# Gate/up products of three experts in whole float32, and the second modulation's columns computed in four strips late in a transformer block on eight NeuronCores

## The chip, the cores and the metric

The kernel runs on all 8 NeuronCores of one Trainium2 chip. The time is device microseconds (us) of the slowest core. The cores don't talk to each other: each holds all keys and values, and computes 128 of the 1024 output rows. Engine names: PE is TensorE (PEld its weight load), DVE is VectorE, ACT is ScalarE, POOL is GpSimd, SP is SyncE, which issues the DMAs.

## The reference, cut to what matters

```python
mod = (_silu(L0_c) @ L0_wmod).reshape(1, 6, 1, -1)
sa, ca, ga, sb, cb, gb = (mod[:, i] for i in range(6))
...
h = _layernorm(x) * (1 + ca) + sa
x = x + ga * attention(h)                  # 16 query heads of 16, 4 key/value heads
h = _layernorm(x) * (1 + cb) + sb          # the second modulation: sb, cb
logits = h @ router_weight.T + router_bias # top 2 of 8, softmax over the two
gate_up = einsum('th,ehj->etj', h, gate_up_proj) + gate_up_proj_bias
gate, up = min(gate_up[..., ::2], 7), clip(gate_up[..., 1::2], -7, 7)
act = (up + 1.0) * gate * sigmoid(1.702 * gate)
out = einsum('te,eth->th', scores, einsum('eti,eih->eth', act, down_proj) + down_proj_bias)
x = x + gb * out
```

T is 1024 and D is 256. Each of the 8 experts has a 256x512 gate/up matrix and a 256x256 down matrix. Every expert is computed for every row.

## The kernel before, in words

Every engine runs one program written out by hand, in order, and waits on semaphores. A contraction over 256 is two chunks of 128 (C is 2).

**Gate/up in three parts.** A float32 matmul is expensive on PE, so each expert's gate/up product is split. `gu_high` is the weight rounded to float32r (a copy on ACT for parts 0 to 7, on DVE for parts 8 to 15, one part being one chunk of one expert, 128x512), `gu_low` the rest (a subtraction on POOL, L369). The rows are split likewise into `h2_high` and `h2_low`. `gate_up(e)` then adds six float32r matmuls of 512 columns to the bias in its bank: high by high (L1104) and high by low (L1105) for both chunks, then low by high (L1109) for both. Where the copies stand is given by `HIGH_AT` (ACT) and `HIGH_AT_DVE` (DVE, after its maxima). The low parts of experts 3 to 7 lie in the buffers of the queries and keys, so that POOL waits until these are free.

**Attention.** The 16 query heads stand in four groups u of four. For each head PE computes two halves of scores (`half_scores`, L933) into three PSUM banks, and DVE takes their maxima in the order of the heads (`half_max`, L678). When a group's maxima are there, DVE splits them into a shift (`split_shift`, L710 to L715), PE transposes the queries with the shift in them (`shift_rows`, L952, into bank 7), and ACT copies them out (`shifted_queries`, L479). Then come eight score products for the group (`unit_scores`, L965, three banks of their own), eight exponentials on ACT (L488), and two products with the values (`values`, L981). The latter are strips: float32 matmuls with 32 stationary columns, one of four heads in each 32-column strip of the array. `attention_out` (ACT, L496) copies the group's result, `head_rows` ("norm", L989) transposes it, `normalise_heads` (DVE, L687 and L689) divides, and `attention_rows` ("attnT", L994) and `attention_columns` (DVE, L695) turn two groups back.

The order on PE is the table `BETWEEN`: after the scores of step n+1 it runs the steps listed for n. "shift", "norm" and "attnT" (and "scale" before the change) all use bank 7. `misc_free_before(what)` makes each of them wait until every earlier one in the table's order has been taken out of the bank. DVE does `normalise_heads(0)` behind the maxima of head 13. Group 0 is gone through in two parts of two heads each.

**The second modulation.** `mod_b_scales` (step "scale", in the first entry of `BETWEEN`) makes four columns, shift and scale in two chunks, as eight float32 products with one moving column each (16 records at L837), and DVE copies them out (L729, L730).

**The end.** After the last values PE does `project_out(0)`, `head_rows(3)`, `attention_rows(1)` and `project_out(1)` (L1007). DVE and POOL then compute the layer norm, PE transposes, ACT and DVE modulate into `h2T`, PE computes the logits (L1090), then `gate_up` of experts 0 to 5. After that, for each expert, come its activation's transposes (L1120), its down product (L1129, float32) and, at the first two, `gate_up` of experts 6 and 7.

**DMAs.** SP issues all of them in order. The two halves of the down weights go last: experts 0 to 3 into `w_mod_b` once the gates' products are done, experts 4 to 7 into the buffer of the first gate/up pair.

Of the kernel before, what the change touches and what calls it, by code (L numbers as in the profile page):

```python
# [8 lines left out]
F32 = mybir.dt.float32  # L9
# [67 lines left out]
def adaln_block(nc, first, x, wmod_a, wmod_b, wqkv, rows, wout, rwt, bgu, bdown, wgu, wdown, out):  # L77

    with ExitStack() as ctx:
# [34 lines left out]
        gu_high = sb("gu_high", [P, EXPERTS, C, 2 * INNER], F32R)  # L114
        gu_low_own = sb("gu_low_own", [P, GU_LOW_FIRST, C, 2 * INNER], F32R)

        down_raw = [w_mod_b[:, :, :].rearrange("p c (e n) -> p (c e) n", e=2), gu_first[:, :].rearrange("p (e n) -> p e n", e=4)]

        def w_down(e):
# [10 lines left out]
        scale_b = sb("scale_b", [P, C])  # L130
        gates_raw = sb("gates_raw", [P, 2, D])
# [52 lines left out]
        size = C * 2 * INNER  # L184
        later = [queries[:, i * size:(i + 1) * size] for i in range(EXPERTS - GU_LOW_FIRST - 1)] + [keys[:, T:T + size]]
        gu_low = [gu_low_own[:, e, :, :] for e in range(GU_LOW_FIRST)] + [m.rearrange("p (c n) -> p c n", c=C) for m in later]

# [22 lines left out]
        tanh_c, silu_step, silu_ready, mod_a_full, mod_a_ready, mod_b_ready = map(  # L210
            sem, ("tanh_c", "silu_step", "silu_ready", "mod_a_full", "mod_a_ready", "mod_b_ready"))
# [28 lines left out]
        MISC += [step for unit in BETWEEN.values() for steps in unit for step in steps if step[0] in ("shift", "scale", "norm", "attnT")]  # L240
# [24 lines left out]
        def _(sp):  # L265
# [46 lines left out]
        def _(pool):  # L312
# [41 lines left out]
            def gu_low_part(i):  # L354

                e, c = divmod(i, C)
# [5 lines left out]
                g = i - GU_LOW_FIRST * C  # L362
                if 0 <= g < G:
                    pool.wait_ge(max_full, HALVES * HPG * (g + 1))
                if G <= g < 2 * G:
                    pool.wait_ge(score_full, score_step(g - G + 1, 0, 0 if g - G else 1))
                if g == 2 * G:
                    pool.wait_ge(score_full, score_step(G, 0, 0))
                nc.gpsimd.tensor_tensor(gu_low[e][:, c, :], w_gu[e // 2][:, e % 2, c, :], gu_high[:, e, c, :].bitcast(F32),  # L369
                                        ALU.subtract).then_inc(gu_lo, 1)  # L370
# [3 lines left out]

# [20 lines left out]

            for i in range(GU_HIGH_FIRST, EXPERTS * C):
                gu_low_part(i)
# [4 lines left out]
        def _(act):  # L402
# [95 lines left out]
            def gu_high_part(i):  # L498

                e, c = divmod(i, C)  # L500
                act.wait_ge(gu_in[e // 2], 16)
                nc.scalar.copy(gu_high[:, e, c, :], w_gu[e // 2][:, e % 2, c, :]).then_inc(gu_hi, 1)  # L502
# [17 lines left out]
            attention_out(G - 1)  # L520

# [5 lines left out]
            act.wait_ge(mod_b_ready, 1)  # L527
            act.wait_ge(misc_free, misc_count(("scale",)))
# [45 lines left out]
        def _(dve):  # L574
# [122 lines left out]
            def gu_high_part(i):  # L697
                e, c = divmod(i, C)
                dve.wait_ge(gu_in[e // 2], 16)
                nc.vector.tensor_copy(gu_high[:, e, c, :], w_gu[e // 2][:, e % 2, c, :]).then_inc(gu_hi_dve, 1)  # L700
# [18 lines left out]
            for n in range(H):  # L719
                if n >= HALF_FIRST:  # L720
                    half_max(n, 0)
                half_max(n, 1)
                if n == HPG // 2 - 1:
                    split_shift(1, 0, 0)
                if n % HPG == HPG - 1:
                    split_shift(n // HPG + 2, n // HPG, 1)
                if n == HPG - 1:
                    dve.wait_ge(misc_full, misc_count(("scale",)))
                    nc.vector.tensor_copy(shift_b[:, :], ps[:, 7, 0:C]).then_inc(mod_b_ready, 1)  # L729
                    nc.vector.tensor_scalar(scale_b[:, :], ps[:, 7, C:2 * C], 1.0, None, ALU.add).then_inc(misc_free, 1)  # L730
                if n == 3 * HPG + 1:
                    normalise_heads(0)
# [11 lines left out]
            attention_columns(1)  # L744

# [9 lines left out]
            dve.wait_ge(mod_b_ready, 1)  # L755
# [77 lines left out]
        def _(pe):  # L833
# [32 lines left out]

            def mod_b_column(i):

                pe.wait_ge(mod_b_in, 16)
                return columns(ps[:, 7, i:i + 1], w_mod_b, D + i * P)  # L870
# [138 lines left out]
            def mod_b_scales():  # L1009
                misc_free_before(("scale",))  # L1010
                for i in range(2 * C):
                    last = mod_b_column(i)
                last.then_inc(misc_full, 1)

            def gate_chunk(b, c):
# [28 lines left out]
                     "gate": gate_chunk, "scale": mod_b_scales, "residual": residual}  # L1044
# [11 lines left out]
            keep_warm(2, 1)  # L1056
            attention_rows(1)
            keep_warm(2, 1)
# [16 lines left out]
            for e in range(GU_AHEAD - 1):  # L1075
                gate_up_bias(e)
            keep_warm(2, 4)
# [16 lines left out]
            def gate_up(e):  # L1094
# [8 lines left out]
                for c in range(C):  # L1103
                    nc.tensor.matmul(ps[:, bank, :], h2_high[:, c, :], gu_high[:, e, c, :], start=False, stop=False)  # L1104
                    nc.tensor.matmul(ps[:, bank, :], h2_high[:, c, :], gu_low[e][:, c, :], start=False, stop=False)  # L1105
                if e == 0:
                    pe.wait_ge(h2_lo, 1)
                for c in range(C):
                    last = nc.tensor.matmul(ps[:, bank, :], h2_low[:, c, :], gu_high[:, e, c, :], start=False, stop=(c == C - 1))  # L1109
# [93 lines left out]
```

## Time and profile before

| | |
|---|---|
| median of 3 runs | 92.0 us (91.97 to 92.02) |
| profiled execution, its own time | 92.22 us |
| its span on the slowest core (5) | 89.7 us |
| spans of the eight cores | 88.6 to 89.7 us |
| mean granted PE clock | 1.000 on all cores |
| PE, DVE, ACT, POOL busy | 82.5, 60.5, 48.5, 42.8 us |

The span runs from the first to the last instruction of the core; 2.5 us of the profiled execution's time lie around it. A busy PE is not a PE at its peak, since its matmuls overlap. A float32 matmul stands in the trace as two records (x2), a float32r matmul and a transpose as one.

### The profile page before, as it was taken

What the parts mean: (1) busy time and instruction counts of PE and PEld (TensorE: products, weight loads), DVE (VectorE), ACT (ScalarE), POOL (GpSimd) and SP (SyncE); (2) the same over time, 40 slices, a digit from 0 to 9 for tenths busy, and PEclk for the clock granted to TensorE, in tenths of its full rate; (3) what the DMA queues carried; (4) which work ended last, traced back from release to release, by engine and by line L of the source; (5) the groups of instructions that cost most, each with busy time, mean ns of one, the idle gap of its engine ahead of it and who ended that gap; (6) DMA issues with size and microseconds to landing.
All of it is one profiled execution on the core that took longest, in us unless ns stands there. A gap on an engine that the chain in (4) does not pass through costs nothing.

```text
span 89.7 us, 1932 instructions; the slowest of 8 cores (88.6 to 89.7 us)
## 1 busy us (share of the span) xinstructions
PE 82.5 (92%) x677; PEld 67.6 (75%) x677; DVE 60.5 (67%) x166; ACT 48.5 (54%) x114; POOL 42.8 (48%) x46
## 2 busy tenths in 40 slices
PE   5999997998979999999999999969999999999980
PEld 5999996977858987777676648747787776788850
DVE  0523877398898599969988997784584992347210
ACT  5000159495686599988659988611235514437310
POOL 7920526000099948999999889897200000000000
DMA  1899999999999400698000000000000000000001
GB/s 45 68 199 364 277 203 283 353 290 362 332 296 321 157 18 0 230 354 336 22 0 0 0 7 0 0 4 7 0 0 0 0 0 0 0 4 0 0 0 58
DMA packets 2649, 10.30 MB, mean 115 GB/s; under 512 B 440, under 2 KB 704, under 8 KB 1744
## 3 DMA queue, kind: packets, MB, share of 16 engines
q1 hardware_dynamic: 2640, 10.18, 37.7%
q8 instruction: 5, 0.08, 0.4%
q14 instruction: 4, 0.03, 0.1%
HBM read 10.05 MB, written 0.13 MB: 114 GB/s over the span
## 4 chain that ended last, share of the span: by engine, by line
PE 58%; DMA 12%; DVE 10%; ACT 9%; SPq 5%; issue 2%; ACTq 0%
DMA rows_all<-in_rows 12%; PE ps L965 8%; PE ps L1129 8%; PE ps L981 7%; PE ps L933 5%; PE ps L1104 4%; PE ps L1109 4%; PE ps L1105 4%; DVE neg_half L678 4%; SPq L267 4%; DVE gu_high L700 3%; ACT probs L488 3%; PE ps L882 2%; PE ps L1120 2%; PE ps L1072 2%
## 5 line engine op out<-in xcount | busy, mean ns | idle before, releaser
L678 DVE TENSOR_REDUCE neg_half<-ps 128x1 f32<-128x512 f32 x32 | 20.4, 684 | 2.6 <-PE ps L933 2.5
L488 ACT ACTIVATE probs<-ps 128x512 f32<-128x512 f32 (+1 forms) x40 | 18.7, 526 | 3.7 <-PE ps L965 3.1
L965 PE MATMUL ps<-queries,keys 128*128 128x512 f32 (+1 forms) x40 | 13.9, 410 | 0.4 <-ACT probs L488 0.4
L843 PE MATMUL ps<-warm 128*128 128x128 f32 x82 | 12.9, 322 | 1.0 <-DVE warm L613 1.0
L843 PEld LDWEIGHTS ps<-warm 128*128 128x128 f32 x82 | 12.4, 237 | 1.1 <-DVE warm L613 1.0
L933 PE MATMUL ps<-keys,queries 128*128 128x512 f32 x32 | 11.5, 422 | 0.4 <-ACT queries L448 0.4
L369 POOL TENSOR_TENSOR queries<-early,gu_high 128x512 fp32r<-128x512 f32 x8 | 10.8, 1376 | 1.1 <-DVE gu_high L700 1.1
L965 PEld LDWEIGHTS ps<-queries,keys 128*128 128x128 f32 x40 | 7.3, 189 | 3.7 <-ACT probs L488 2.0
L981 PE MATMUL ps<-probs,v_op 128*32 128x128 f32 x256 | 8.4, 275 | 0.0
L981 PEld LDWEIGHTS ps<-probs,v_op 128*32 128x32 f32 x256 | 6.6, 109 | 1.6 <-issue 1.1
L700 DVE CAST gu_high<-early 128x512 fp32r<-128x512 f32 x8 | 7.4, 970 | 0.0
L552 ACT COPY probs<-ps 128x256 f32<-128x256 f32 x8 | 3.0, 372 | 8.0 <-PE ps L1120 7.9
L327 POOL TENSOR_TENSOR rstd<-var_eps,minus_half 128x2 f32<-128x2 f32 (+1 forms) x5 | 3.7, 735 | 7.6 <-DVE var_eps L584 7.6
L806 DVE SCALAR_TENSOR_TENSOR probs<-probs,ps 128x256 f32<-128x256 f32 x8 | 3.3, 417 | 5.5 <-ACT probs L545 5.5
L933 PEld LDWEIGHTS ps<-keys,queries 128*128 128x128 f32 x32 | 5.8, 188 | 1.4 <-DVE keys L671 0.6
L412 ACT ACTIVATE early<-x_sb,minus_mean,rstd 128x256 f32<-128x256 f32 x4 | 2.3, 603 | 8.1 <-DVE minus_mean L601 8.1
L1104 PE MATMUL ps<-gu_high,keys 128*128 128x512 f32 x16 | 6.5, 405 | 0.0
L369 POOL TENSOR_TENSOR gu_low_own<-gu_first,gu_high 128x512 fp32r<-128x512 f32 x4 | 5.1, 1282 | 1.6 <-ACT gu_high L502 1.5
L337 POOL TENSOR_SCALAR b_gu_raw<-b_gu_raw 40x256 f32<-40x256 f32 x1 | 0.9, 855 | 9.2 <-PE ps L933 9.2
L577 DVE BATCH_NORM_STATS2 stats<-x_sb 128x6 f32<-128x256 f32 x8 | 3.0, 415 | 3.3 <-DMA x_sb<-in_x 3.3
L1109 PE MATMUL ps<-gu_high,keys 128*128 128x512 f32 x16 | 5.0, 396 | 0.0
L882 PE MATMUL ps<-w_qkv,early 128*128 128x128 f32 x32 | 4.1, 281 | 0.7 <-DMA w_qkv<-in_wqkv 0.6
(144 smaller groups left out, 166.5 us busy)
## 6 DMA issues: line engine op xcount, KB each, us to landing
early<-in_wgu SPq DMA_DIRECT2D x3, 1024.0 KB, 9.4
x_sb<-in_x SPq DMA_DIRECT2D x4, 256.0 KB, 7.8
w_mod_b<-in_wmod_b SPq DMA_DIRECT2D x1, 1024.0 KB, 11.7
gu_first<-in_wgu SPq DMA_DIRECT2D x1, 1024.0 KB, 14.6
w_mod_b<-in_wdown SPq DMA_DIRECT2D x1, 1024.0 KB, 6.2
gu_first<-in_wdown SPq DMA_DIRECT2D x1, 1024.0 KB, 7.9
w_mod_a<-in_wmod_a SPq DMA_DIRECT2D x1, 512.0 KB, 8.1
w_qkv<-in_wqkv SPq DMA_DIRECT2D x1, 384.0 KB, 9.8
```

What stands on the lines that cost most here:

```text
L369: nc.gpsimd.tensor_tensor(gu_low[e][:, c, :], w_gu[e // 2][:, e % 2, c, :], gu_high[:, e, c, :].bitcast(F32), ALU.subtract).then_inc(gu_lo, 1)
L488: nc.scalar.activation(probs[:, quad % PROB_BUFS, kt % 4, cols], ps[:, MAX_BANKS + n % SCORE_BANKS, cols], ACT.Exp, scale=1.0 / HD).then_i ...
L678: nc.vector.tensor_reduce(neg_half[:, n, half:half + 1], ps[:, at % MAX_BANKS, :], AXIS_X, ALU.max, negate=True).then_inc(max_done, 1)
L700: nc.vector.tensor_copy(gu_high[:, e, c, :], w_gu[e // 2][:, e % 2, c, :]).then_inc(gu_hi_dve, 1)
L843: nc.tensor.matmul(ps[:, bank, 0:P], warm[:, :], warm[:, :], start=True, stop=True)
L882: last = nc.tensor.matmul(ps[:, 4 + half, at:at + 2 * KV], hT[:, c, t * P:(t + 1) * P], w_qkv[:, c, D:QKV], start=(c == 0), stop=(c == C - 1))
L933: nc.tensor.matmul(ps[:, at % MAX_BANKS, :], q_max[:, g, i, :], k_op[:, g // 2, half * BLK:(half + 1) * BLK], start=True, stop=True).then_ ...
L965: nc.tensor.matmul(ps[:, MAX_BANKS + n % SCORE_BANKS, cols], k_op[:, u // 2, kt * P:(kt + 1) * P], q_exp[:, u, heads, :].rearrange("p i t ...
L981: last = nc.tensor.matmul(ps[i * VW:(i + 1) * VW, 6, 0:P], v_op[:, kt, u, :], probs[:, quad % PROB_BUFS, j, i * P:(i + 1) * P], start=(kt ...
L1104: nc.tensor.matmul(ps[:, bank, :], h2_high[:, c, :], gu_high[:, e, c, :], start=False, stop=False)
L1109: last = nc.tensor.matmul(ps[:, bank, :], h2_low[:, c, :], gu_high[:, e, c, :], start=False, stop=(c == C - 1))
L1129: last = nc.tensor.matmul(ps[:, 0, 0:D], actT[:, e % 2, c, :], w_down(e)[:, c, :], start=False, stop=(e == EXPERTS - 1 and c == IC - 1))
```

## The change

Experts 0, 6 and 7 (`WHOLE`) multiply `h2T` with the raw gate/up weights in float32, two matmuls of 512 columns each; they have no high and low parts. For the other five the split stays: 10 parts instead of 16, of which ACT copies 8 and DVE 2, and POOL subtracts 10. The low parts have a buffer of their own, so POOL's waits for queries and keys are gone. `HIGH_AT` puts ACT's copies at later steps.

`mod_b_scales` and its two DVE copies are gone from the first group. In their place `modulation_strips` stands behind `head_rows(3)`: eight float32 matmuls of 128 moving columns with 32 stationary ones, two for each strip of bank 2. ACT copies the bank out, `modulation_columns` transposes it back into bank 2, and DVE takes the columns with a stride. Two single `keep_warm` matmuls are removed, and the down weights of experts 0 to 3 are loaded only once the strips are done; those of experts 4 to 7 go first, into a buffer of their own.

In `BETWEEN`, several steps move.

```diff
 BETWEEN = {
-    (0, 0): ((("scale",),), (("head", 4),), (("gate", 0, 1),), (("head", 5),), (("shift", 0, 1), ("gate", 1, 0)), (),
+    (0, 0): ((), (("head", 4),), (("gate", 0, 1),), (("head", 5),), (("shift", 0, 1), ("gate", 1, 0)), (),
              (("head", 6),), (("gate", 1, 1),)),
-    (0, 1): ((("head", 7),), (), (), (("head", 8),), (), (("shift", 1, 1), ("head", 9)), (("values", 0),), (("head", 10),)),
-    (1, 1): ((), (), (("head", 11), ("values", 1)), (("head", 12),), (("shift", 2, 1), ("head", 13), ("norm", 0)), (),
-             (("head", 14), ("values", 2)), ()),
-    (2, 1): ((("head", 15),), (), (("values", 3),), (), (("shift", 3, 1),), (), (("norm", 1), ("values", 4)), ()),
-    (3, 1): ((), (), (("values", 5),), (("residual",),), (("norm", 2),), (), (("attnT", 0), ("values", 6)), ()),
+    (0, 1): ((("head", 7),), (), (), (("head", 8),), (("head", 9),), (), (("shift", 1, 1), ("values", 0),), (("head", 10),)),
+    (1, 1): ((), (), (("head", 11), ("values", 1)), (("head", 12),), (("norm", 0), ("head", 13)), (),
+             (("shift", 2, 1), ("values", 2), ("head", 14)), ()),
+    (2, 1): ((("head", 15),), (), (("values", 3), ("shift", 3, 1)), (), (), (), (("norm", 1), ("values", 4)), ()),
+    (3, 1): ((), (), (("values", 5),), (), (("residual",), ("norm", 2),), (), (("attnT", 0), ("values", 6)), ()),
 }
-GU_LOW_FIRST = 3
+WHOLE = (0, 6, 7)
+SPLIT = tuple(e for e in range(8) if e not in WHOLE)
-GU_HIGH_FIRST = 4
+GU_HIGH_FIRST = 2
-HIGH_AT = {(0, 0, 0): (1,), (0, 0, 4): (2,), (0, 0, 7): (3,), (0, 1, 1): (4,), (0, 1, 4): (5,),
-           (0, 1, 5): (6,), (1, 1, 0): (7,)}
-HIGH_AT_DVE = ((8, 9), (10, 11, 12), (13, 14, 15))
+HIGH_AT = {(0, 0, 4): (1,), (0, 1, 1): (2,), (0, 1, 5): (3,), (1, 1, 0): (4,), (1, 1, 2): (5,), (1, 1, 5): (6,), (2, 1, 1): (7,)}
+HIGH_AT_DVE = ((8,), (9,), ())
...
-            for i in range(2):
+            for i in (1, 0):
                 if i == 0:
                     sp.wait_ge(gates_full, 2 * C)
-                else:
-                    sp.wait_ge(gu_lo, 2 * C)
+                    sp.wait_ge(mod_b_full, 1)
                 sp.dma_start(down_raw[i], wdown[:, i * n:(i + 1) * n, :]).then_inc(down_in[i], 16)
...
             attention_out(G - 1)
+            act.wait_ge(mod_b_full, 1)
+            nc.scalar.copy(mod_b_rows[:, :], ps[:, 2, 0:P]).then_inc(mod_b_copied, 1)
...
-                if n == HPG - 1:
-                    dve.wait_ge(misc_full, misc_count(("scale",)))
-                    nc.vector.tensor_copy(shift_b[:, :], ps[:, 7, 0:C]).then_inc(mod_b_ready, 1)
-                    nc.vector.tensor_scalar(scale_b[:, :], ps[:, 7, C:2 * C], 1.0, None, ALU.add).then_inc(misc_free, 1)
...
             attention_columns(1)
+            dve.wait_ge(mod_b_full, 2)
+            nc.vector.tensor_copy(shift_b[:, :], ps[:, 2, 0:2 * VW:VW]).then_inc(mod_b_ready, 1)
+            nc.vector.tensor_scalar(scale_b[:, :], ps[:, 2, 2 * VW:4 * VW:VW], 1.0, None, ALU.add).then_inc(mod_b_ready, 1)
...
+            def modulation_strips():
+                pe.wait_ge(max_done, HALVES * H)
                 for i in range(2 * C):
-                    last = mod_b_column(i)
-                last.then_inc(misc_full, 1)
+                    for c in range(C):
+                        last = nc.tensor.matmul(ps[i * VW:(i + 1) * VW, 2, 0:P], silu_rep[:, c, 0:VW],
+                                                w_mod_b[:, c, D + i * P:D + (i + 1) * P], start=(c == 0), stop=(c == C - 1))
+                last.then_inc(mod_b_full, 1)
+
+            def modulation_columns():
+                pe.wait_ge(mod_b_copied, 1)
+                nc.tensor.transpose(ps[:, 2, 0:P], mod_b_rows[:, :], ident).then_inc(mod_b_full, 1)
...
             head_rows(G - 1)
-            keep_warm(2, 1)
+            modulation_strips()
             attention_rows(1)
-            keep_warm(2, 1)
+            modulation_columns()
             project_out(1).then_inc(proj_full, 1)
...
-                pe.wait_ge(gu_lo, (e + 1) * C)
-                if e == 0:
+                if e in WHOLE:
+                    pe.wait_ge(gu_in[e // 2], 16)
+                    for c in range(C):
+                        last = nc.tensor.matmul(ps[:, bank, :], h2T[:, c, :], w_gu[e // 2][:, e % 2, c, :], start=False,
+                                                stop=(c == C - 1))
+                else:
...
```

## Rows read from the trace of the kernel before

**Rows 1.** The page: busy time of each engine, share of the span, instructions.

```profile
PE 82.5 (92%) x677; PEld 67.6 (75%) x677; DVE 60.5 (67%) x166; ACT 48.5 (54%) x114; POOL 42.8 (48%) x46
```

**Rows 2.** Chain that ended last, first group: start, duration, what.

```profile
28.70 1.68 PE ps L837 x16
...
31.18 0.43 PE ps L1020 x2
...
32.16 0.50 ACT gu_high L502
```

**Rows 3.** Timeline, DVE from the first group's shift on: start, duration, instruction, idle before.

```profile
29.41 0.16 DVE L715 TENSOR_REDUCE qx<-max_parts 128x2 f32<-128x4 f32 x1
...
30.87 5.09 DVE L678 TENSOR_REDUCE neg_half<-ps 128x1 f32<-128x512 f32 x8 [0.23 <-PE ps L933]
...
35.99 0.16 DVE L710 TENSOR_REDUCE max_parts<-neg_half 128x4 f32<-128x8 f32 x1
...
36.33 2.51 DVE L678 TENSOR_REDUCE neg_half<-ps 128x1 f32<-128x512 f32 x4
...
39.58 2.48 DVE L678 TENSOR_REDUCE neg_half<-ps 128x1 f32<-128x512 f32 x4 [0.73 <-PE ps L933]
...
45.08 0.17 DVE L687 RECIPROCAL rden<-ps 128x4 f32<-128x4 f32 x1
...
45.29 0.22 DVE L689 TENSOR_TENSOR attn<-ps,rden 128x64 f32<-128x64 f32 x1
...
45.43 1.28 DVE L678 TENSOR_REDUCE neg_half<-ps 128x1 f32<-128x512 f32 x2
```

**Rows 4.** Timeline, PE, ACT and DVE in the second and third group.

```profile
39.14 0.63 PE L933 MATMUL ps<-keys,queries 128*128 128x512 f32 x2
...
42.95 0.60 PE L952 MATMUL ps<-first_sb,qx 128*128 128x128 f32 x4
...
46.41 0.73 PE L965 MATMUL ps<-queries,keys 128*128 128x512 f32 x2
...
46.95 2.07 ACT L488 ACTIVATE probs<-ps 128x512 f32<-128x512 f32 x4 [1.04 <-PE ps L965]
...
48.99 0.16 DVE L715 TENSOR_REDUCE qx<-max_parts 128x4 f32<-128x8 f32 x1
...
49.60 0.60 PE L952 MATMUL ps<-first_sb,qx 128*128 128x128 f32 x4
...
50.24 0.59 ACT L479 CAST queries<-ps 128x512 fp32r<-128x512 f32 x1
...
52.68 2.07 ACT L488 ACTIVATE probs<-ps 128x512 f32<-128x512 f32 x4 [0.38 <-PE ps L965]
```

**Rows 5.** Chain that ended last, end of the attention.

```profile
51.21 1.01 PE ps L981 x32
...
57.15 2.83 DVE gu_high L700 x3
59.98 0.10 DVE rden L687
...
60.48 0.31 PE ps L994
...
61.16 0.70 PE ps L1007 x2
```

**Rows 6.** Timeline, `head_rows` of the last group.

```profile
59.27 0.30 PE L989 MATMUL ps<-first_sb,attn_raw 128*128 128x128 f32 x1
```

**Rows 7.** Chain that ended last, gate/up and down products.

```profile
68.47 0.23 PE ps L1104
...
69.41 0.47 PE ps L1109 x2
...
78.88 0.86 PE ps L1129 x4
```

**Rows 8.** Windows, PE alone: stretch, PE busy (records), granted clock, DMA share, GB/s.

```profile
59.50:60.50 1.00, 0.32 (x4) 1.00 0.00 0
```

More of the change, by code:

```diff
@@ L112, in adaln_block @@
         kx = early[:, 2 * pair_size:3 * pair_size].bitcast(F32R).rearrange("p (t g b d) -> p t g b d", t=KT, g=G, b=4)
-        gu_high = sb("gu_high", [P, EXPERTS, C, 2 * INNER], F32R)
-        gu_low_own = sb("gu_low_own", [P, GU_LOW_FIRST, C, 2 * INNER], F32R)
-        down_raw = [w_mod_b[:, :, :].rearrange("p c (e n) -> p (c e) n", e=2), gu_first[:, :].rearrange("p (e n) -> p e n", e=4)]
+        gu_high = sb("gu_high", [P, len(SPLIT), C, 2 * INNER], F32R)
+        gu_low = sb("gu_low", [P, len(SPLIT), C, 2 * INNER], F32R)
+        down_last = sb("down_last", [P, EXPERTS // 2, IC * D])
+        down_raw = [w_mod_b[:, :, :].rearrange("p c (e n) -> p (c e) n", e=2), down_last[:, :, :]]
         def w_down(e):
@@ L183, in adaln_block @@
         h2_high, h2_low = (keys[:, i * D:(i + 1) * D].rearrange("p (c t) -> p c t", c=C) for i in range(2))
-        size = C * 2 * INNER
-        later = [queries[:, i * size:(i + 1) * size] for i in range(EXPERTS - GU_LOW_FIRST - 1)] + [keys[:, T:T + size]]
-        gu_low = [gu_low_own[:, e, :, :] for e in range(GU_LOW_FIRST)] + [m.rearrange("p (c n) -> p c n", c=C) for m in later]
         x_biased, out_bias, x1 = (x_sb[:, t, :] for t in (1, 2, 3))
@@ L239, in adaln_block @@
         MISC = [("shift", 0, 0)]
-        MISC += [step for unit in BETWEEN.values() for steps in unit for step in steps if step[0] in ("shift", "scale", "norm", "attnT")]
+        MISC += [step for unit in BETWEEN.values() for steps in unit for step in steps if step[0] in ("shift", "norm", "attnT")]
         MISC += [("norm", G - 1), ("attnT", 1)]
@@ L360, in gu_low_part @@
                     pool.wait_ge(gu_hi_dve, i - GU_HIGH_ACT + 1)
[L362 to L369, printed above, removed]
+                nc.gpsimd.tensor_tensor(gu_low[:, k, c, :], w_gu[e // 2][:, e % 2, c, :], gu_high[:, k, c, :].bitcast(F32),
                                         ALU.subtract).then_inc(gu_lo, 1)
@@ L394, in _ @@
             nc.gpsimd.tensor_tensor(x_biased[:, :], x_sb[:, 0, :], out_bias[:, :], ALU.add).then_inc(x_biased_ready, 1)
-            for i in range(GU_HIGH_FIRST, EXPERTS * C):
+            for i in range(GU_HIGH_FIRST, len(SPLIT) * C):
                 gu_low_part(i)
@@ L498, in gu_high_part @@
             def gu_high_part(i):
-                e, c = divmod(i, C)
+                k, c = divmod(i, C)
+                e = SPLIT[k]
                 act.wait_ge(gu_in[e // 2], 16)
-                nc.scalar.copy(gu_high[:, e, c, :], w_gu[e // 2][:, e % 2, c, :]).then_inc(gu_hi, 1)
+                nc.scalar.copy(gu_high[:, k, c, :], w_gu[e // 2][:, e % 2, c, :]).then_inc(gu_hi, 1)
             shifted_queries(0, 0)
@@ L524, in _ @@
             nc.scalar.copy(x1[:, :], ps[:, 0, 0:D]).then_inc(x1_ready, 1)
-            act.wait_ge(mod_b_ready, 1)
-            act.wait_ge(misc_free, misc_count(("scale",)))
+            act.wait_ge(mod_b_ready, 2)
             act.wait_ge(xT_full, HALVES + 1)
@@ L1043, in _ @@
             steps = {"head": head_scores, "values": values, "shift": shift_rows, "norm": head_rows, "attnT": attention_rows,
-                     "gate": gate_chunk, "scale": mod_b_scales, "residual": residual}
+                     "gate": gate_chunk, "residual": residual}
             order = [(u, kt, part) for u, part in BETWEEN for kt in range(KT)]
@@ L1097, in gate_up @@
                     gate_up_bias(e)
-                pe.wait_ge(gu_lo, (e + 1) * C)
-                if e == 0:
+                if e in WHOLE:
[4 more added lines that the diff above has]
+                else:
+                    k = SPLIT.index(e)
+                    pe.wait_ge(gu_lo, (k + 1) * C)
                     pe.wait_ge(h2_hi_act, 1)
                     pe.wait_ge(h2_hi_dve, 1)
[L1103 to L1106, printed above, removed]
+                    for c in range(C):
+                        nc.tensor.matmul(ps[:, bank, :], h2_high[:, c, :], gu_high[:, k, c, :], start=False, stop=False)
+                        nc.tensor.matmul(ps[:, bank, :], h2_high[:, c, :], gu_low[:, k, c, :], start=False, stop=False)
                     pe.wait_ge(h2_lo, 1)
-                for c in range(C):
-                    last = nc.tensor.matmul(ps[:, bank, :], h2_low[:, c, :], gu_high[:, e, c, :], start=False, stop=(c == C - 1))
+                    for c in range(C):
+                        last = nc.tensor.matmul(ps[:, bank, :], h2_low[:, c, :], gu_high[:, k, c, :], start=False,
+                                                stop=(c == C - 1))
                 last.then_inc(gu_full, 1)
```

22 lines of the change are left out of this document (11 added, 11 removed).

## The prediction

> **What bounds the kernel now.** I read four views, in this order. The page's busy times come first: PE leads with 92%, but DVE, ACT and POOL are each busy for about half of the span or more, so that the average alone doesn't say who sets the end [rows 1]. The chain of waits does: read in order of time it is PE nearly throughout the experts, from the first float32r gate/up product to the last down product, without a gap [rows 7]. There a microsecond of PE work is a microsecond of the kernel. In the attention the chain changes hands: PE with the "scale" products [rows 2], ACT with exponentials and weight copies, PE again, and at the end DVE with three weight copies ahead of the last normalisation [rows 5]. The timeline of DVE then shows how dense the maxima stand: 0.63 us from one to the next (5.09 less the 0.68 of one, over 7), with gaps only where PE is late [rows 3]. The timeline of PE and ACT gives the delays between engines [rows 4]. So the change has to be followed in three stretches.
>
> **1. Experts, PE in whole float32.** A split expert is six float32r matmuls of 512 columns: four at 0.23 us and the pair of L1109 at 0.47, which is 1.40 us [rows 7]. No row shows a float32 product of 512 columns. The nearest is the down product: two float32 matmuls of 256 columns are four records and 0.86 us, so two of 512 columns are 1.72 us [rows 7]; the gates' product, 0.43 us for one of 256, says the same [rows 2]. Each whole expert costs 0.32 us more, three cost **+0.96**. Could something hide this? The products begin right behind the logits as before, since PE gets to them only when `h2T` is there; that h2_high isn't needed gains nothing, as PE stood at no wait for it. The activation's transposes and the down products follow without a gap [rows 7], and ACT and DVE run ahead of PE there. Nothing covers the 0.96. Bounds: +0.9 to +1.1.
>
> **2. The first group gains.** "scale" held PE for 1.68 us [rows 2], and DVE, whose shift of the group ended at 29.57, began head 4 only at 30.87 [rows 3]. Now head 4's scores are there by 29.3 and DVE begins at 29.5: 1.37 earlier. ACT has three weight copies fewer in this group (0.50 each [rows 2]), so it isn't the limit any more; DVE is. Eight maxima (5.04) and one split (0.34, from 35.99 to 36.33) bring DVE to head 8 at 34.9 instead of 36.33 [rows 3]. The second half of head 9 waits for a bank that head 8's first maximum frees, at 35.6. Behind it on PE stand, in order, that half (0.23), two 256-column scores (0.23), four transposes (0.43), the values (1.01), a score (0.23) and only then head 10: 37.8. DVE gets it 0.44 later, as at 39.14 and 39.58 [rows 3, 4]: 38.2 instead of 39.58. Here the kernel is 1.35 us ahead.
>
> **3. The second group loses it again.** Before, `shift(2,1)` stood ahead of `norm(0)` in the table and needed only the maxima of heads 8 to 11. Now it stands behind it, and by `misc_free_before` it waits until DVE has done `normalise_heads(0)`, which DVE does behind the maxima of head 13. From 38.2 DVE needs four maxima (2.52), a split (0.34), four maxima (2.52) and the normalisation (0.43, as from 45.08 to 45.51 [rows 3]): 44.0. PE, with its scores done at about 42.6, stands idle for some 1.4 us, and starts the shift at 44.05; before it was at 42.95 [rows 4]. Queued behind it on PE are the values and head 14, and behind these the next group's first score. The shift takes 0.6 from a standing start (0.43 in a full queue), the values 1.01 [rows 4, 5], so head 14 starts at 45.65 and DVE, idle since 44.05, gets it at 46.1, against 45.43 before [rows 3]. The first exponential of the third group comes at 46.6 (46.95 before, [rows 4]).
>
> Four maxima and a split (2.95) put the third shift's DVE part to 49.05 (49.15 before, the row at 48.99 and its 0.16 [rows 4]). ACT's copy comes 0.64 behind PE's start, as from 49.60 to 50.24 [rows 4]: at 49.7. But ACT now has that copy behind three exponentials instead of five: it has done these, with a weight copy among them, by 48.7, and stands idle for 1.0 us. Behind the copy it has five exponentials to do (2.6) and the group's small copy (0.2, an estimate from the 0.50 of one four times as wide [rows 2]), where before there were three. PE's last two scores wait for banks that these exponentials free, until 51.55, then come the transpose of norm(1) and the values (1.1), and the fourth group's first score at 52.9. Its exponential is at 53.4, where it was at 52.68 [rows 4]. So at that point the kernel is **0.75 behind**, after having been 1.35 ahead. The fourth group has the same order of work in all that matters and passes this on: the residual's 0.43 moves one step, within a stretch where PE waits for ACT.
>
> Bounds of this term. If DVE stood without any gap from 29.5 on, norm(0) would be done at 43.2 and all that follows 0.8 earlier: the fourth group would start at -0.05. On the other side, PE falling behind once more by one values step gives +1.1. I take +0.75, since DVE's gap before head 10 was 0.73 in the row where PE had the same order [rows 3].
>
> **4. The join before the layer norm.** The times here count from `head_rows(3)`, at 59.27 before [rows 6]. Its result is out 0.33 later; DVE was busy with weight copies until 59.98 [rows 5]. Without these DVE starts 0.3 earlier, and the attention's transpose could come at 0.88 instead of 1.21 (60.48). But the strips now stand ahead of it on PE. Bounds from the row of the values: 32 records in 1.01 us [rows 5], so 16 are 0.5 if they overlap as well as there; if none overlaps, 16 records at 0.107 (a quarter of 0.43 for half the columns [rows 2]) are 1.7. In the values two successive records share a strip, here four do, so I take 0.9. They end at 1.0, and with the delay of 0.2 that I allow for the change of tile size (the score behind the values took 0.54 from 46.41 to its exponential at 46.95, against 0.44 for the one ahead of a maximum [rows 3, 4]) the transpose comes at 1.2: as before. ACT's copy of the strips and their transposition lie beside DVE's copy of the attention's columns, where PE stood idle before (60.48 to 61.16 [rows 5]); DVE's two small copies lie beside `project_out(1)`, 0.70 [rows 5]. If the strips take 0.5, this term is -0.3; at 1.7 it is +0.9. I take **0.0**.
>
> The Trainium skill ("TensorE: Matmul & The Clock Gate", section "The mechanism") says that matmuls run beside each other when they sit in different tiles of the array, and yet finish strictly in order. By that rule alone four records in one strip would go one after another and only the change of strip overlap, 13 lengths of 0.107 or 1.4 us as an estimate, and the term would be +0.5.
>
> **What else moves at no cost.** POOL has six low parts fewer and no waits for queries; the variance's power was never held by it. ACT's weight copies in the second group fall into its idle time ahead of the shift; the one in the third group is counted. The down weights of experts 0 to 3 are now issued behind the strips, at about 61, and the first down product (78.88 before [rows 7]) needs them some 18 us later; the other half comes earlier. If that load were late, it would cost its full delay.
>
> **Sum.** 92.22 of the profiled execution + 0.75 + 0.0 + 0.96 = 93.93. That execution was 0.22 over the median of the runs, so the forecast against the median of 92.0 is **93.7 us**, its own range 93.2 to 94.2.
>
> **The rivals.**
> - *The forecast (50%)*: slower by 1.7.
> - *The middle comes out even (27%)*: DVE's maxima stand without gaps, the wait for norm(0) is 0.8 shorter, and only PE's float32 work is left, with a join between -0.3 and 0.0: 92.6 to 93.0. For it: DVE is nearly dense already. Against: PE has the values ahead of head 10.
> - *The strips go one by one (10%)*: the join costs 0.5 to 0.9: 94.2 to 94.6. For it is their order, against it the 0.032 us per record in the values [rows 5].
> - *The front's gain survives (9%)*: the shift of group 2 isn't held up. The 1.35 us then pass through all groups: 92.0 - 1.35 + 0.96 = 91.6, and with quick strips 91.3. From this shift to the fourth group's first score my count is 8.85 us, so the change becomes a gain if the shift starts before 42.4, that is if norm(0) is done 1.6 us sooner than I work out. Against it: even a DVE without gaps isn't done before 43.2.
> - *The parts cancel (4%)*: within 0.2 us of 92.0, which is about what a measurement of this kernel can tell from no change (0.2%).
>
> Should PE's clock fall in the new idle stretch, it would be worse than the range. The trace speaks against it: in a microsecond in which PE was busy for 0.32, the granted clock stayed at 1.00 [rows 8].
>
> The cases above give faster 9%, same 4%, slower 87%. The range 92.4 to 94.5 leaves out the faster and the equal ones and the worst of the strips, some 17%.
>
> **What the profile afterwards would show.** Right: no L837 for `w_mod_b` and DVE's head 4 at 29.5; DVE idle and PE idle ahead of the second group's shift, at about 42.6 to 44.0, released by norm(0); ACT idle some 1 us ahead of the third group's copy; the strips within 1 us and project_out(1) about 0.75 later than before; 1.72 us for each of experts 0, 6 and 7, and PE without gaps after the logits. Wrong: if the shift's wait is under 0.5 us, the middle is even; if strips show 0.107 us each, the join is the loss; if the stretch from the logits to the end isn't longer by about 1 us, PE wasn't the bound there.

## The result, and the profile after it

The changed kernel takes 93.95 us (median of 4 runs, 93.88 to 95.48), the kernel before 92.01; the ratio is 1.020, with a 95% interval from 1.017 to 1.024. The forecast was 93.7. This and all ratios below are made without the runs in which a die was disturbed, which lie some per cent higher.

The busy times of the page tell nothing of it: PE and ACT have about as much work as before [rows 1], DVE and POOL less.

```profile
PE 83.1 (90%) x668; PEld 64.4 (70%) x668; DVE 54.1 (59%) x160; ACT 48.8 (53%) x115; POOL 34.5 (38%) x40
```

The timeline of the changed kernel does (start, duration, instruction, idle before and what ended it). First the front and the second group:

```profile
27.60 1.29 DVE L670 TENSOR_REDUCE neg_half<-ps 128x1 f32<-128x512 f32 x2 [0.29 <-PE ps L920]
...
29.25 5.06 DVE L670 TENSOR_REDUCE neg_half<-ps 128x1 f32<-128x512 f32 x8
...
38.38 2.48 DVE L670 TENSOR_REDUCE neg_half<-ps 128x1 f32<-128x512 f32 x4 [1.22 <-PE ps L920]
...
43.89 0.17 DVE L679 RECIPROCAL rden<-ps 128x4 f32<-128x4 f32 x1
44.09 0.22 DVE L681 TENSOR_TENSOR attn<-ps,rden 128x64 f32<-128x64 f32 x1
44.37 0.42 PEld L939 LDWEIGHTS ps<-first_sb,qx 128*128 128x128 f32 x4 [1.55 <-DVE attn L681]
44.37 0.66 PE L939 MATMUL ps<-first_sb,qx 128*128 128x128 f32 x4 [1.11 <-DVE attn L681]
...
45.06 0.59 ACT L469 CAST queries<-ps 128x512 fp32r<-128x512 f32 x1 [1.40 <-PE ps L939]
...
46.51 2.48 DVE L670 TENSOR_REDUCE neg_half<-ps 128x1 f32<-128x512 f32 x4 [2.19 <-PE ps L920]
```

Head 4's maxima start at 29.25 instead of 30.87 [rows 3]; 0.23 of this is only that the core got to head 3 earlier. Then the second shift, `shift(2,1)` (L939), waits for DVE's division of norm(0), L681: PE's matmuls stand for 1.11 us and its weight loads for 1.55. Behind it ACT stands for 1.40 and DVE, whose next work is head 14, for 2.19. Then the third group:

```profile
49.29 0.16 DVE L708 TENSOR_REDUCE qx<-max_parts 128x4 f32<-128x8 f32 x1
...
49.60 0.63 PE L939 MATMUL ps<-first_sb,qx 128*128 128x128 f32 x4 [0.32 <-DVE qx L708]
...
50.26 0.59 ACT L469 CAST queries<-ps 128x512 fp32r<-128x512 f32 x1 [1.20 <-PE ps L939]
...
51.40 0.50 PE L952 MATMUL ps<-queries,keys 128*128 128x512 f32 x1 [0.70 <-ACT probs L478]
...
54.16 2.07 ACT L478 ACTIVATE probs<-ps 128x512 f32<-128x512 f32 x4 [0.68 <-PE ps L952]
```

The third shift, `shift(3,1)`, starts at 49.60, exactly where it did before, and ACT's copy at 50.26 against 50.24 [rows 4]. Still the fourth group's first exponential comes at 54.16 instead of 52.68: more of the group's exponentials stand behind that copy. Last, the chain that ended last, at the join and in the experts (start, duration, what):

```profile
60.90 0.15 PE ps L976
61.05 0.67 PE ps L1001 x16
61.72 0.02 issue
61.74 0.28 ACT mod_b_rows L513
62.02 0.04 issue
62.06 0.33 PE ps L1007
62.39 0.67 PE ps L994 x2
...
66.75 1.82 PE ps L1097 x4
...
76.35 1.72 PE ps L1097 x4
```

The 16 records of the strips take 0.67 us, and they fill most of PE's time until the attention's transpose is due. The chain leads through them and through ACT's copy, but only just: in the timeline `project_out` starts at 62.36, 0.05 behind the end of DVE's copy of the attention's columns (62.02 to 62.31), while PE's transposition of the strips (62.06, 0.33) ends at about the same time. At most the strips tie there with the attention's own path. `head_rows(3)` (at 60.75 in the timeline) to the last `project_out` is 1.6 us, before it was 1.9 (59.27 to 61.16 [rows 5, 6]). A whole expert takes 1.72 us (1.82 the first, right behind the logits).

**How the kernels are compared.** Up to head 3's maxima PE and DVE have the same work in all programs. When they get there (27.4 to 28.8 us in these profiles) differs by more than 1 us between the cores of one execution as well, for the most part with the landing of the first DMAs. The table counts from DVE's first maximum of head 3: to the first exponential of the fourth group (after the middle), to the layer norm's statistics (after the join), and to the last multiplication on DVE (the end). All columns are us from each run's timeline; in brackets the difference from the kernel before. On the eight cores of one execution these counts agree within 0.2 us, so that the differences are steady; but each program was traced once or twice.

| kernel | head 3 at | fourth group | statistics | end | ratio of times (95%) |
|---|---|---|---|---|---|
| before | 27.83 | 24.85 | 34.07 | 59.31 | |
| changed | 27.60 | 26.56 (+1.71) | 35.50 (+1.43) | 61.68 (+2.37) | 1.020 (1.017 to 1.024) |
| e1 shift(2,1) back | 28.04 | 25.10 (+0.25) | 34.02 (-0.05) | 60.20 (+0.89) | 1.008 (1.003 to 1.013) |
| e2 shift(3,1) back | 27.57 | 25.27 (+0.42) | 34.20 (+0.13) | 60.37 (+1.06) | 1.008 (1.003 to 1.012) |
| e3 table back | 27.85 | 23.49 (-1.36) | 32.42 (-1.65) | 58.62 (-0.69) | 0.985 (0.978 to 0.992) |
| e4 table only | 28.82 | 27.94 (+3.09) | 36.88 (+2.81) | 62.12 (+2.81) | 1.030 (1.023 to 1.038) |
| e5 strips only | 28.11 | 23.43 (-1.42) | 32.62 (-1.45) | 57.83 (-1.48) | 0.976 (0.968 to 0.985) |
| e6 experts only | 27.72 | 24.78 (-0.07) | 33.72 (-0.35) | 59.91 (+0.60) | 1.001 (0.996 to 1.006) |
| e8 one whole expert | 27.87 | 23.39 (-1.46) | 32.33 (-1.74) | 57.86 (-1.45) | 0.982 (0.972 to 0.991) |
| e9 strips, ACT's copies late | 27.92 | 23.33 (-1.52) | 34.33 (+0.26) | 59.57 (+0.26) | 0.998 (0.993 to 1.003) |
| e10 head 10 early | 27.37 | 24.40 (-0.45) | 33.32 (-0.75) | 58.85 (-0.46) | 0.991 (0.987 to 0.994) |

The changed kernel's +2.37 against its profiled execution: it reached head 3 0.23 earlier, and 2.1 us lay around its span instead of 2.5. That leaves about 93.9, as measured, against 92.22. The second of these is no accident of one execution: in the runs of the five kernels with three whole experts 2.0 to 2.3 us lie around the span, in those of the kernel before 1.7 to 3.0, with a median of 2.5. No row shows why. It is one reason why most ratios of times lie below what the trace gives (1.94 us in the medians here, 2.37 in the trace).

### The profile page after: what moved, and what is told of

The parts are those of the page before. It is cut to its first block, busy times and chain, and to the rows that moved or that the text cites. A ratio compares the mean times of both kernels' runs of the same rounds, so it can differ in the third digit from the quotient of the medians.

```text
span 91.8 us, 1898 instructions; the slowest of 8 cores (90.6 to 91.8 us)
## 1 busy us (share of the span) xinstructions
PE 83.1 (90%) x668; PEld 64.4 (70%) x668; DVE 54.1 (59%) x160; ACT 48.8 (53%) x115; POOL 34.5 (38%) x40
## 4 chain that ended last, share of the span: by engine, by line
PE 57%; DVE 15%; DMA 11%; SPq 6%; ACT 4%; issue 3%; ACTq 0%
DVE neg_half L670 12%; DMA rows_all<-in_rows 11%; PE ps L968 8%; PE ps L1130 8%; PE ps L952 6%; PE ps L1097 6%; PE ps L920 5%; SPq L267 4%; PE ps L939 3%; PE ps L1109 3%; PE ps L1106 3%; PE ps L1105 3%; PE ps L869 2%; PE ps L1121 2%; PE ps L1066 2%
## 5 line engine op out<-in xcount | busy, mean ns | idle before, releaser
L952 PE MATMUL ps<-queries,keys 128*128 128x512 f32 (+1 forms) x40 | 13.3, 396 | 1.2 <-ACT probs L478 1.1
L920 PE MATMUL ps<-keys,queries 128*128 128x512 f32 x32 | 12.6, 435 | 1.0 <-ACT queries L438 0.4
L835 PE MATMUL ps<-warm 128*128 128x128 f32 x78 | 12.0, 323 | 1.0 <-DVE warm L605 1.0
L835 PEld LDWEIGHTS ps<-warm 128*128 128x128 f32 x78 | 11.7, 237 | 1.1 <-DVE warm L605 1.0
L360 POOL TENSOR_TENSOR gu_low<-early,gu_high 128x512 fp32r<-128x512 f32 x8 | 10.2, 1302 | 1.4 <-DVE gu_high L693 1.4
L952 PEld LDWEIGHTS ps<-queries,keys 128*128 128x128 f32 x40 | 7.2, 188 | 4.7 <-ACT probs L478 3.3
L968 PE MATMUL ps<-probs,v_op 128*32 128x128 f32 x256 | 8.4, 275 | 0.0
L920 PEld LDWEIGHTS ps<-keys,queries 128*128 128x128 f32 x32 | 5.8, 188 | 3.3 <-issue 2.3
L968 PEld LDWEIGHTS ps<-probs,v_op 128*32 128x32 f32 x256 | 6.6, 109 | 1.6 <-ACT probs L478 0.8
L679 DVE RECIPROCAL rden<-ps 128x4 f32<-128x4 f32 x4 | 0.7, 180 | 7.7 <-PE ps L976 7.7
L532 ACT ACTIVATE probs<-ps 128x256 f32<-128x256 f32 x8 | 3.1, 387 | 3.1 <-PE ps L1109 1.9
L939 PE MATMUL ps<-first_sb,qx 128*128 128x128 f32 x16 | 2.7, 279 | 2.1 <-DVE attn L681 1.1
L869 PEld LDWEIGHTS ps<-w_qkv,early 128*128 128x128 f32 x32 | 3.7, 191 | 1.1 <-ACT early L418 0.6
L469 ACT CAST queries<-ps 128x512 fp32r<-128x512 f32 (+1 forms) x5 | 2.5, 501 | 3.7 <-PE ps L939 3.7
```

What stands on the lines that cost most here:

```text
L360: nc.gpsimd.tensor_tensor(gu_low[:, k, c, :], w_gu[e // 2][:, e % 2, c, :], gu_high[:, k, c, :].bitcast(F32), ALU.subtract).then_inc(gu_lo, 1)
L835: nc.tensor.matmul(ps[:, bank, 0:P], warm[:, :], warm[:, :], start=True, stop=True)
L869: last = nc.tensor.matmul(ps[:, 4 + half, at:at + 2 * KV], hT[:, c, t * P:(t + 1) * P], w_qkv[:, c, D:QKV], start=(c == 0), stop=(c == C - 1))
L920: nc.tensor.matmul(ps[:, at % MAX_BANKS, :], q_max[:, g, i, :], k_op[:, g // 2, half * BLK:(half + 1) * BLK], start=True, stop=True).then_ ...
L939: last = nc.tensor.transpose(ps[:, 7, i * P:(i + 1) * P], qx[:, u, i, :].bitcast(F32), ident)
L952: nc.tensor.matmul(ps[:, MAX_BANKS + n % SCORE_BANKS, cols], k_op[:, u // 2, kt * P:(kt + 1) * P], q_exp[:, u, heads, :].rearrange("p i t ...
```

## The experiments

**e1: the second shift back in its place.**

```diff
-    (1, 1): ((), (), (("head", 11), ("values", 1)), (("head", 12),), (("norm", 0), ("head", 13)), (),
-             (("shift", 2, 1), ("values", 2), ("head", 14)), ()),
+    (1, 1): ((), (), (("head", 11), ("values", 1)), (("head", 12),), (("shift", 2, 1), ("head", 13), ("norm", 0)), (),
+             (("head", 14), ("values", 2)), ()),
```

> The changed kernel with one row of the table restored: in the second group shift(2,1) stands ahead of norm(0) again, and head 14 ahead of values(2). If the late shift is what lost the front's gain: the shift starts at about 41.5 us instead of 44.4, DVE's gap of 2.2 us ahead of head 14 goes, the first exponential of the fourth group comes some 2 us earlier than in the changed kernel (at about 52), and the time is 91.6 to 92.2 us. Rival, the loss in the middle has another source (order of PE, weight copies of ACT): above 93.0 us.

Measured: 1.008, that is about 92.7, above the 91.6 to 92.2 expected. The fourth group comes 1.46 us earlier than in the changed kernel, not 2. DVE's gap of 2.2 us is gone. What was expected beyond is held back at the next place: ACT stands for 0.94 us ahead of the third copy. The timeline of e1:

```profile
44.67 1.28 DVE L670 TENSOR_REDUCE neg_half<-ps 128x1 f32<-128x512 f32 x2
46.67 1.29 DVE L670 TENSOR_REDUCE neg_half<-ps 128x1 f32<-128x512 f32 x2 [0.73 <-PE ps L920]
...
49.24 0.59 ACT L469 CAST queries<-ps 128x512 fp32r<-128x512 f32 x1 [0.94 <-PE ps L939]
```

So the cause was right and its size too large: the third shift's place is the second one.

**e2: the third shift back in its place.**

```diff
-    (2, 1): ((("head", 15),), (), (("values", 3), ("shift", 3, 1)), (), (), (), (("norm", 1), ("values", 4)), ()),
+    (2, 1): ((("head", 15),), (), (("values", 3),), (), (("shift", 3, 1),), (), (("norm", 1), ("values", 4)), ()),
```

> The changed kernel with only the third group's row restored: shift(3,1) two steps later, so that ACT has five exponentials ahead of the copy instead of three. If ACT's idle time ahead of that copy (1.2 us) is a loss of its own: 0.5 to 0.8 us less, 93.1 to 93.4 us. Rival, the copy's place doesn't matter since the shift itself is late: 93.8 to 94.1 us.

Measured: 1.008 again, the fourth group 1.29 us earlier. That is a larger gain than expected. The late second shift is still there (DVE idle for 2.20 us), yet ACT has five exponentials ahead of the copy and doesn't wait for it. The timeline of e2:

```profile
46.48 2.48 DVE L670 TENSOR_REDUCE neg_half<-ps 128x1 f32<-128x512 f32 x4 [2.20 <-PE ps L920]
...
50.40 0.59 ACT L469 CAST queries<-ps 128x512 fp32r<-128x512 f32 x1
50.88 1.58 ACT L478 ACTIVATE probs<-ps 128x512 f32<-128x512 f32 x3
52.84 2.07 ACT L478 ACTIVATE probs<-ps 128x512 f32<-128x512 f32 x4 [0.38 <-PE ps L952]
```

The copy comes 0.14 later than in the changed kernel (50.40 and 50.26), and the fourth group 1.3 earlier. What counts is not when the copy comes but how much of ACT's work is left behind it: three exponentials and no small copy, instead of five and one.

**e3: the whole table back.** The rows of e1 and e2, and the rows (0, 1) and (3, 1) as well, as before the change.

> The changed kernel with all moved steps of the table back in their old places; strips and whole experts stay. If the table's moves carry the loss: 91.4 to 91.9 us, that is the front's gain of 1.3 and the join's 0.3 kept, less 0.96 for the experts. Rival, the moves are neutral and strips and experts carry it: above 93.3 us.

Measured: 0.985 (a median of 91.12), faster than expected by the ratio; by its trace 0.69 under the kernel before, where 0.7 = 1.36 + 0.29 - 0.96 was to be expected. The fourth group is 3.07 us earlier than in the changed kernel. Of this 1.46 and 1.29 are those of e1 and e2, and 0.32 is left for the other two rows, if the parts simply add (no run has those two rows alone). It can be seen where: DVE's gap ahead of head 10 is 0.73 here (the timeline of e3) and 1.22 in the changed kernel, since head 9 stands behind shift(1,1) again. This gap goes with the row (0, 1) and with nothing else: on all cores it is 1.20 to 1.22 in the four kernels that have the change's row (changed, e1, e2, e4) and 0.67 to 0.74 in those that have the old one (before, e3, e5, e6, e8, e9).

```profile
34.97 2.48 DVE L670 TENSOR_REDUCE neg_half<-ps 128x1 f32<-128x512 f32 x4
38.19 2.52 DVE L670 TENSOR_REDUCE neg_half<-ps 128x1 f32<-128x512 f32 x4 [0.73 <-PE ps L920]
```

**e4: only the table's moves**, in the kernel before.

> The kernel before with only the table's moves; the scale products stay in front, all experts stay split. If the wait of shift(2,1) for norm(0) carries the loss: the normalisation is done at about 45.6 us, the shift starts 2.6 us later than before, the fourth group some 2.3 us later: 93.8 to 94.6 us. Rival, the moves are neutral: 91.9 to 92.3 us.

Measured: 1.030, the middle 3.09 us later: more than expected, since the third shift's place costs here too. The second shift's matmuls wait 1.11 us for norm(0), as in the changed kernel, and ACT 1.40 and 1.59 ahead of its two copies. The rows are of its timeline. The slowest core's granted clock was 0.98 over the whole span, but 1.00 from 40 to 90 us, and the other seven cores give the same count for the fourth group within 0.1.

```profile
46.99 0.66 PE L952 MATMUL ps<-first_sb,qx 128*128 128x128 f32 x4 [1.11 <-DVE attn L689]
...
47.69 0.59 ACT L479 CAST queries<-ps 128x512 fp32r<-128x512 f32 x1 [1.40 <-PE ps L952]
...
52.88 0.58 ACT L479 CAST queries<-ps 128x512 fp32r<-128x512 f32 x1 [1.59 <-PE ps L952]
```

With the scale products in front the fourth group is at 27.94, without them (the changed kernel) at 26.56: the front's 1.38 lasts through the middle with this table too.

**e5: only the strips**, in the kernel before.

```diff
-    (0, 0): ((("scale",),), (("head", 4),), ...
+    (0, 0): ((), (("head", 4),), ...
...
             head_rows(G - 1)
-            keep_warm(2, 1)
+            modulation_strips()
             attention_rows(1)
-            keep_warm(2, 1)
+            modulation_columns()
```

> The kernel before with only the second modulation's columns moved: no scale products in front, strips behind head_rows(3). All experts split, table otherwise as before. If the front's gain lasts when nothing waits for norm(0): first maxima 1.35 us earlier and a fourth group 1.2 to 1.4 us earlier, a join of -0.3 to 0.0 (DVE still copies weights ahead of the last normalisation): 1.3 to 1.6 us under the kernel before, a ratio of 0.983 to 0.986. Rival, the front's gain is taken by ACT, which here keeps all its copies in the first groups: under 0.6 us, ratio above 0.993.

Measured: 0.976, from two runs, and 0.981 when taken again (e11); both are faster than expected by the ratio, while the trace is within what was expected. The middle gains 1.42 us and the end 1.48. ACT, with all its copies in the first groups, doesn't take it back.

**e6: only the experts.** Whole products for 0, 6 and 7, ten split parts and ACT's copies as in the change; scale products and table as before.

> The kernel before with only the experts changed: 0, 6 and 7 whole in float32, ten parts split and placed as in the change, own buffers; scale products in front and the table as before. Price of PE's work +0.96, less 0.3 at the last normalisation that DVE's copies held up, less what ACT gains in the first group (0 to 0.3): 0.4 to 0.7 us over the kernel before, ratio 1.004 to 1.008. Rival, the experts' stretch isn't bound by PE: ratio below 1.000.

Measured: 1.001 (0.996 to 1.006), under what was expected, though the interval reaches to the middle of it. The trace gives +0.60, as expected: -0.07 in the middle, -0.28 at the join, +0.95 in the experts. The three parts of the change, measured alone, are thus 2.81, -1.48 and +0.60, together 1.93, against 2.37 for the whole. The join's gain of 0.28 is in two of them (in e4 it is the difference of 3.09 and 2.81) and can presumably be had only once; 0.16 stays over.

**e8: one whole expert.** As e3, and:

```diff
-WHOLE = (0, 6, 7)
+WHOLE = (7,)
-HIGH_AT_DVE = ((8,), (9,), ())
+HIGH_AT_DVE = ((8,), (9, 10, 11), (12, 13))
```

> The changed kernel with the old table and only expert 7 whole (14 split parts, of which DVE copies six in its idle times; the last down weights go into the buffer of the first gate/up pair as before). If each whole expert costs 0.32 us and DVE has room for the four further copies: 0.64 us under the kernel with the old table and three whole experts, about 2.1 us under the kernel before, ratio 0.975 to 0.980. Rival, the copies hold up a normalisation or POOL falls behind: no gain over that kernel, ratio 0.984 or more.

Measured: 0.982 and 0.984 (e12), less than expected by the ratio. By the trace it is 0.76 under e3 on the slowest cores (57.86 and 58.62), and 0.64 between the medians of the eight cores (57.84 and 58.48), which is two whole experts of 0.32.

**e9: strips only, with ACT's copies at the change's steps** (`HIGH_AT` and `GU_HIGH_FIRST = 2` of the change; all experts split).

> The strips-only kernel with ACT's weight copies at the later steps of the change. If ACT is a limit of the first group there: 0.2 to 0.5 us less than strips only. Rival: ACT has room, and POOL, which still has 16 low parts and starts 14 of them only behind the gates, ends after 61 us and holds up the layer norm: 0.3 us or more above strips only.

Measured: 0.998, 1.74 us behind strips only at the end, all of it between the fourth group and the statistics. ACT was no limit: the fourth group is only 0.10 earlier. But the loss is not where the rival put it either: POOL's own instruction for the layer norm (the power of the variance) waits 0.48 us for DVE, as it does in e5, and not for POOL's other work. POOL works without a stop to 62.7, and DVE's weight copies become slow beside it (the eight keep it busy for 9.8 us together, in e5 for 7.3). First DVE and POOL of e9, then of e5:

```profile
48.64 11.41 POOL L371 TENSOR_TENSOR queries<-early,gu_high 128x512 fp32r<-128x512 f32 x8
60.02 2.68 POOL L371 TENSOR_TENSOR keys<-early,gu_high 128x512 fp32r<-128x512 f32 x2
...
52.27 3.76 DVE L703 CAST gu_high<-early 128x512 fp32r<-128x512 f32 x3
...
57.00 3.33 DVE L703 CAST gu_high<-early 128x512 fp32r<-128x512 f32 x3
60.26 0.17 DVE L690 RECIPROCAL rden<-ps 128x4 f32<-128x4 f32 x1
```

```profile
51.69 2.64 DVE L704 CAST gu_high<-early 128x512 fp32r<-128x512 f32 x3
...
56.01 2.81 DVE L704 CAST gu_high<-early 128x512 fp32r<-128x512 f32 x3
58.74 0.17 DVE L691 RECIPROCAL rden<-ps 128x4 f32<-128x4 f32 x1
```

Three copies take 3.76 and 3.33 us instead of 2.64 and 2.81, and each time the normalisation behind them waits: the last one starts 32.3 us behind head 3 instead of 30.6. What e9 showed is that DVE and POOL are what limits the join there, through the copies.

**e10: head 10 ahead of the first values**, in e8's kernel.

```diff
-    ... (("shift", 1, 1), ("head", 9)), (("values", 0),), (("head", 10),)),
+    ... (("shift", 1, 1), ("head", 9)), (("head", 10), ("values", 0)), ()),
```

> The one-whole-expert kernel with head 10's scores one step earlier, ahead of the first values (in its table the values stand first). If PE's order there is what leaves DVE idle before head 10 (0.7 us in that kernel): the idle time falls to 0.1 or less and norm(0) and the second group's shift come 0.5 us earlier; 0.3 to 0.5 us under the one-whole-expert kernel if that lasts to the end. Rival: the values and the first exponential of the second group come 0.46 us later and ACT, which is nearly full in that group, gives it back: within 0.1 us of it.

Measured: 0.991, slower than e12 beside it (0.984). DVE's gap ahead of head 10 closes, and one of 1.72 us opens ahead of head 11: head 10's second half waits on PE for a bank, the values come behind it, and ACT stands 1.86 us for the second group's first exponential (0.80 in e8). The rival was right in kind and far too small: it said within 0.1 us, and by the trace the end is 0.99 later than in e8. The timeline of e10:

```profile
38.42 0.60 ACT L480 ACTIVATE probs<-ps 128x512 f32<-128x512 f32 x1 [1.86 <-PE ps L954]
...
39.84 1.29 DVE L672 TENSOR_REDUCE neg_half<-ps 128x1 f32<-128x512 f32 x2 [1.72 <-PE ps L922]
```

**e11 and e12: strips only and one whole expert again**, in one session.

> The strips-only kernel again, beside the next one on the same chip. Its trace had the last instruction 1.48 us earlier than before, counted from the first group: ratio 0.980 to 0.988.

> The one-whole-expert kernel again: 1.45 us earlier in its trace by the same count, so the same as strips only within 0.1 us, ratio 0.980 to 0.988. If each whole expert costs 0.32 us and the last normalisation gives back as much as it did with three, the two kernels are equal; if the difference of their first measurement (0.976 and 0.982) was real, strips only is 0.5 us faster.

Measured: 0.981 (0.977 to 0.985) and 0.984 (0.979 to 0.989). Both are as expected. In these traces the ends stand 57.95 and 57.83 us behind head 3. The two can't be told apart; both are some 1.5 us faster than the kernel before and over 3 us faster than the changed one. By the trace they are the fastest of all kernels here; by the ratios alone e3 (0.985) can't be told from them.

## Why the prediction was right, and where its sizes were off

The forecast of 93.7 is 0.25 under the median, and the mechanism was the forecast one: the wait for norm(0) costs more than the front gains, and PE's work in the experts comes on top. That the number came so close is luck in part: the middle was priced 0.96 too low and the join 0.28 too high, and of the 0.68 that this leaves the most was taken off by two things that the sum did not hold (last point).

- **Experts, +0.96: right.** From the logits (DVE's addition at 66.79) to the end it is 22.49 us, before 21.53 (65.61 to 87.14): +0.96. The price from a float32 product of half the width was exact (1.72), and nothing hid it.
- **Front, 1.35: right.** 1.38 (e4 against the changed kernel), 1.42 (e5). DVE reached head 4 1.39 us earlier, counted from head 3, where 1.37 was forecast.
- **The wait for norm(0): right in place and mechanism.** PE's matmuls waited 1.11 us and its weight loads 1.55, 1.4 was said; the shift began at 44.37 instead of 44.05. e1 takes the wait away and gains 1.46.
- **"So at that point the kernel is 0.75 behind": this is the term that was mis-sized.** It measured 1.71, counted from head 3. Of the missing 0.96, 0.4 was lost by head 10: DVE's idle time there was 1.22, and the kernel 0.96 ahead instead of 1.35. The chain of the changed kernel shows the queue that I had added up:

```profile
35.52 0.47 PE ps L920
35.99 0.24 PE ps L952 x2
36.23 0.44 PE ps L939 x4
36.67 1.01 PE ps L968 x32
37.68 0.43 PE ps L952
```

These are the second half of head 9 (L920), two scores of the group (L952), the shift (L939), the values (L968) and one more score. The half behind a standstill takes 0.47 and the score behind the values 0.43; the sum had 0.23 for each. The second price stood in the kernel before (38.87 in its chain that ended last):

```profile
38.87 0.43 PE ps L965
```

The forecast also leaned on "DVE's gap before head 10 was 0.73 in the row where PE had the same order". The order was not the same: the change moves head 9 in the row (0, 1), and the gap of 1.22 goes with that row (e3). By head 14 the delay was 0.6. The rest, 0.3 to 0.4, came between the third split and the fourth group, at ACT's copy and at PE's two scores behind it.

- **The third shift's place.** The prediction saw that ACT would stand 1.0 us ahead of that copy (1.20 measured) and counted it within the one term, as part of the late second shift. It is a cause of equal weight: e2 gains 1.29 with the second shift still late. And it makes the bound doubtful that the fourth group would start at -0.05 if DVE stood without any gap: in e1 the second shift is earlier than that bound supposes, and the fourth group is still at +0.25. For the middle to come out even, the third shift's place had to be undone as well.
- **The join, 0.0: mis-sized by 0.28.** Strips took 0.67, not 0.9. The normalisation was 0.3 earlier as forecast, and nothing of it was given back. The same -0.28 shows in e6, without any strips: it is DVE's copies that are gone. With the copies kept and strips alone (e5) the join is at -0.03.
- **Strips one by one (10%): wrong.** 16 records in 0.67 us are 0.042 each, where 0.107 was the estimate for a lone one.
- **PE's clock in the new idle stretch:** it didn't fall, the slowest core's granted clock was 1.00 over its span. The late load of the down weights cost nothing either: issued at 61.78, it took 6.1 us, and the first down product stands at 80.84.
- **The luck.** The three measured terms sum to 1.71 - 0.28 + 0.96 = 2.39. In the profiled execution an earlier arrival at head 3 (0.23) and a shorter time around the span (0.4) took most of the excess off again, and the forecast had neither. In the medians the difference is 1.94.

The Trainium skill ("TensorE: Matmul & The Clock Gate", section "The mechanism") has matmuls finish in strict order, from which I had made 1.4 us for the strips. The 0.67 measured doesn't agree with that reading: the strips' records, four in a row to a strip, took 0.042 us each, against 0.032 in the values with two in a row.

That the lost time hangs on the table is shown by e1 to e4; that experts and strips cost +0.60 and -1.48 by e6 and e5. ACT's later weight copies, a rival for the loss in the middle, are cleared: e6 has them and its fourth group is at -0.07, and in e9 they move it by 0.10. What is only argued is how the middle's missing 1.0 us splits behind head 10: no kernel takes away one of those delays alone.

## What to carry to other kernels

In a queue written out by hand, look up for each moved step which earlier step's consumer it now waits for (here a shared PSUM bank), and when that consumer gets to it in its own queue. For an operand that another engine copies, count the work that stands behind the copy: moved ahead of its data, the copy becomes a wait, and what stood ahead of it is done late. And when a queue is added up, take each matmul's price from a row in which it has the same neighbour: a score that takes 0.23 us among scores took 0.43 behind the values, and two such places cost 0.4 us here.

## What the runs showed of the hardware

A weight copy on DVE (128x512 float32 to float32r, both in SBUF) took from 0.41 to 1.56 us in the kernel before. In the changed kernel, at 53.07, with POOL idle, it took 0.42:

```profile
53.07 0.42 DVE L693 CAST gu_high<-early 128x512 fp32r<-128x512 f32 x1
...
53.57 1.28 POOL L360 TENSOR_TENSOR gu_low<-early,gu_high 128x512 fp32r<-128x512 f32 x1 [1.37 <-DVE gu_high L693]
```

With POOL at work all the time the means of three were 1.11 and 1.25 (e9), with single copies from 0.45 to 1.54; one of POOL's instructions alone takes 1.28. The Trainium skill ("SBUF — State Buffer", section "Who interferes with whom") says that only the port pair shared by the two engines causes contention and that it is an exclusive lock; the traces agree as far as they go: 0.42 alone, and with POOL at work never more than 0.42 and one of its instructions together (1.57 was the longest in any kernel here). That is what e9 lost. In the changed kernel DVE has only two such copies, and they took 0.47 (beside POOL) and 0.42.
